# A recommendation model on one core: SyncE brings one field of every odd tile by single rows, ScalarE's queue sends the sums, and the prologue's table pieces are split in another order

## The chip, the cores and the metric

One core of a Trainium2 chip. The time is the device time of one execution of the whole kernel in microseconds; less is better. TensorE, VectorE, ScalarE, GpSimd and SyncE are called PE, DVE, ACT, POOL and SP, as the profile does.

## The reference

For 2048 samples, 32 sparse fields of 6250 rows of 64 floats, all float32:

```python
emb = tables[jnp.arange(F)[None, :], sparse]          # 2048 x 32 x 64
Lz = jnp.einsum('bfe,dfe->bd', emb, Wz) + bz
inner = jnp.einsum('bie,bje->bij', emb, emb)
Lp_inner = jnp.einsum('bij,dij->bd', inner, Wpi) + bpi
s = emb.sum(axis=1)
outer = s[:, :, None] * s[:, None, :]
Lp_outer = jnp.einsum('bij,dij->bd', outer, Wpo) + bpo
L1 = Lz + Lp_inner + Lp_outer + B1
h = jnp.tanh(jnp.concatenate([L1, dense], axis=1) @ W1 + b1)
h = jnp.tanh(h @ W2 + b2)
out = (h @ W3 + b3)[:, 0]
```

## The kernel before

The batch is cut into 16 tiles of 128 samples. Each engine has an order of its own written out by hand, and the engines meet at semaphores only. The first two tiles (0 and 1) stand alone, then a loop runs over pairs of tiles, and the last two stand alone again.

**Gathering.** A tile's 32 field slots come in four quarters of eight. Thirty slots are gathered by POOL, one indirect DMA a slot (128 rows of 256 bytes), into `emb[:, parity, slot, :]`, which has two buffers by parity of the tile; a gather of tile t waits until PE has transposed the same quarter of tile t-2 (`transposed`). The last two slots ("hot" ones, 30 and 31) are not gathered: their whole tables lie in SBUF and PE picks rows by products with one-hot matrices (`fetch_hot`, in three bf16 parts `hot_tab`; for tiles 0 and 1 `fetch_exact` in float32), DVE marks the one-hots (`mark_hot`) and reduces the result into `emb` (`pick_hot`).

**A tile on PE.** PE transposes a quarter (`transposes(t, parity, use, j)`), DVE copies it to `linT` (`quarter_in`), ACT spreads it into `xg` (`spread_quarter`), DVE sums it (`quarter_sum`). `step(t)` runs the transposes of tile t among the contractions of tile b = t-1: `sum_halves`, `grams` (four groups, moved out of PSUM half by DVE `gram_lo` and half by ACT `gram_hi`; group g waits until both moved group g-2), `contract_linear`, `contract_inner`, and of tile t-2: `contract_outer`, the layers. `contract_outer` needs `pairs`, the products of the sums with the rotated sums: ACT copies the sums to `s_twice` (`sums_to_sbuf`), SP stores them to a DRAM scratch, waits, and loads them back rotated in two DMAs (`rotate_sums`), and DVE multiplies (`form_pairs`).

**The prologue.** SP loads all inputs. The two hot tables are split into bf16 parts, 14 pieces (C1 = 7 a table), through four PSUM rooms: ACT casts a whole table (`high_parts`), copies a piece to PSUM (`piece_to_psum`), DVE subtracts (`take_high`), ACT casts (`mid_part`), DVE subtracts (`take_mid`); `split_pieces(lo, hi)` is a loop of them with a lag of two. These pieces stand between the quarters of tile 0 in a written order. PE's `step(1, ...)` starts when tile 0 is all spread and summed (`half_ready`). In that step ACT and DVE also add a mirrored weight (`mirror_to_psum`, `add_mirror`, counted by `wpo_summed`), whose storage is the room of the rotated sums.

Of the kernel before, what the change touches and what calls it, by code (L numbers as in the profile page):

```python
# [14 lines left out]
NQ = 4  # L15
DMA_INC = 16
ROUND = float(3 << 22)


def build_rec(nc, sparse_t, dense_t, tables, wz_t, wpi_t, wpo_a, wpo_b, w1, w2, w3,  # L20
              bias_cols, b3, ident, stack, hot_t, quot_no, rest_no, out):
    F, V, E = tables.shape
    B = out.shape[0]
# [17 lines left out]
    C2 = rest_no.shape[1]  # L41
    HC = C2 * E
    HOT = [F - 1 - n for n in range(NH)]
    COLD = [[c for c in range(j * CQ, (j + 1) * CQ) if c not in HOT] for j in range(NQ)]
# [5 lines left out]
    with ExitStack() as ctx:  # L50
# [22 lines left out]
        dense_y = sb("dense_y", [F + 1, B])  # L73
        dense_sb = dense_y[0:DD, :]
        y_sb = dense_y[F:F + 1, :]
        tanh_warm = sb("tanh_warm", [P, 1])
# [5 lines left out]
        from_end = sb("from_end", [P, NT * F])  # L82
        in_field = sb("in_field", [P, NT * F])
        row_of = raw

        hot_raw = sb("hot_raw", [P, NH, C1, HC])
        hot_tab = sb("hot_tab", [P, NH, 3, C1, HC], BF16)
# [111 lines left out]
        @block.sync  # L199
        def _(sp):  # L200
            sp.dma_start(base_and_raw[:, 0:2 * F], sparse_t[:, 0:2 * F]).then_inc(raw_loaded, DMA_INC)
            sp.dma_start(raw[:, F:], sparse_t[:, 2 * F:]).then_inc(raw_rest_loaded, DMA_INC)
            sp.dma_start(id_sb[:], ident).then_inc(id_loaded, DMA_INC)
            sp.dma_start(stack_sb[:], stack).then_inc(id_loaded, DMA_INC)
            sp.dma_start(bias_sb[:], bias_cols).then_inc(bias_loaded, DMA_INC)
            sp.dma_start(quot_sb[:], quot_no).then_inc(bias_loaded, DMA_INC)
            sp.dma_start(rest_sb[:], rest_no).then_inc(bias_loaded, DMA_INC)
            for n in range(NH):
                sp.dma_start(hot_raw[:, n], hot_t[:, n].rearrange("p (a n) -> p a n", n=HC)).then_inc(
                    hot_loaded, DMA_INC)  # L210
# [11 lines left out]
            def rotate_sums(t):  # L222
                sp.wait_ge(s_ready, t + 1)
                sp.dma_start(s_dram, s_twice[:]).then_inc(s_stored, DMA_INC)
                sp.wait_ge(s_stored, (t + 1) * DMA_INC)
                if isinstance(t, int) and t == 0:
                    sp.wait_ge(wpo_summed, SUM_STEPS)
                for h in range(2):
                    chunks = NR - h
                    src = bass.AP(tensor=s_dram.tensor, offset=h * TB,  # L230
                                  ap=[[TB, E], [2 * TB, chunks], [1, TB]])
                    sp.dma_start(s_rot[h * E:(h + 1) * E, 0:chunks, :], src).then_inc(rot_loaded, DMA_INC)

            rotate_sums(0)
            with sp.Fori(1, NT - 1) as t:
                rotate_sums(t)
            sp.wait_ge(s_ready, NT)
            sp.dma_start(s_dram, s_twice[:]).then_inc(s_stored, DMA_INC)
            sp.wait_ge(s_stored, NT * DMA_INC)
            for r, (lo, hi) in enumerate(ROUNDS):  # L240
                for h in range(2):
                    chunks = min(hi, NR - h) - lo
                    src = bass.AP(tensor=s_dram.tensor, offset=(h + 2 * lo) * TB,
                                  ap=[[TB, E], [2 * TB, chunks], [1, TB]])
                    sp.dma_start(s_rot[h * E:(h + 1) * E, lo:lo + chunks, :], src).then_inc(round_loaded[r], DMA_INC)
            sp.wait_ge(y_ready, 1 + NT)
            sp.dma_start(out.rearrange("(a n) -> a n", a=1), y_sb).then_inc(out_stored, DMA_INC)
            sp.wait_ge(out_stored, DMA_INC)

        @block.gpsimd  # L250
        def _(pool):
            for t in range(NT):
# [3 lines left out]
                for j in range(NQ):  # L256
                    if t >= 2:
                        pool.wait_ge(transposed, quarter(t - 2, j))
                    for c in COLD[j]:
# [238 lines left out]
        def _(dve):  # L498
# [59 lines left out]
            def divide_hot():  # L558
# [18 lines left out]
                                            ALU.is_equal).then_inc(rest_ready, 1)  # L577
                dve.wait_ge(rest_ready, 3 * NH + 2)

            def next_quotients(t):  # L580
                nc.vector.tensor_copy(quot_now[:], hot_quot[:, :, bass.ds(t, 1)].rearrange("p n a -> p (n a)")).then_inc(
                    quot_ready, 1)
# [75 lines left out]
            def step(t, parity, first=False, last=False):  # L658
# [16 lines left out]
                if not first:  # L675
                    form_pairs(b)
                quarter_in(t, parity, 1)
                if first:
                    form_pairs(b)
                if not last:  # L680
                    mark_hot(t + 1)
                quarter_sum(t, parity, 0)
                quarter_sum(t, parity, 1)
                if last:
                    quarter_in(t, parity, 2)
                    quarter_sum(t, parity, 2)
# [8 lines left out]
                    bias_l1(b)  # L695
                quarter_sum(t, parity, 3)

            divide_hot()
# [23 lines left out]
            take_mid(PIECES - 2)  # L722
            take_mid(PIECES - 1)
            dve.wait_ge(bias_step, 3)

            step(1, 1, first=True)
# [13 lines left out]
        def _(act):  # L740
# [54 lines left out]
            def bias_upper_l1():  # L795
                act.wait_ge(l1_turned, NT)
                nc.scalar.activation(l1[:, 1, :], s_bank[:, 1, :], ACT.Identity,
                                     bias=l1_bias[:, 1:2]).then_inc(upper_l1_ready, 1)

            def tanh1(t):  # L800
                act.wait_ge(layer1_done, t + 1)
                bank = ps_last if isinstance(t, int) and t == NT - 1 else ps_mlp
# [13 lines left out]
            def step(t, parity, first=False):  # L816
                b, x = t - 1, t - 2
                sums_to_sbuf(b)
                gram_hi(b, 0)
                for g in range(1, NQ):  # L820
                    if first:
                        mirror_to_psum(2 * g - 2, 2 * g)
# [2 lines left out]
                    gram_hi(b, g)  # L825
                if first:
                    mirror_to_psum(2 * NQ - 2, SUM_STEPS)
                if not first:
                    tanh2(x)
                    store_y(x)  # L830
# [17 lines left out]
            split_pieces(13, PIECES)  # L848
# [84 lines left out]
```

## Time and profile before

| what | us |
|---|---|
| median of three runs (lowest, highest) | 643.99 (643.88, 644.79) |
| the profiled execution, device time | 644.85 |
| its span, first to last instruction | 643.0 |
| PE busy | 601.3 (94%) |
| POOL busy | 453.4 (71%) |
| DVE, ACT busy | 390.6 (61%), 350.5 (55%) |

POOL's busy time counts the descriptor writing of a gather, not the 0.3 us between two of them. The time between issue and landing of a DMA is not busy time of the queue that issued it. Some matmul ends are modelled, so a busy PE is not PE at its peak.

### The profile page before, as it was taken

The numbers are of one execution on the slowest core, as the hardware profiler recorded it, in microseconds if no ns is written. First come the engines' busy times: TensorE is split into PE (matmuls) and PEld (weight loads), VectorE is DVE, ScalarE is ACT, GpSimd is POOL, SyncE is SP. The second block draws the span as 40 slices with busy tenths as digits, with TensorE's granted clock in tenths as the row PEclk, the third lists the DMA queues.
The fourth block names the chain that finished last, engine by engine and source line by source line (L and its number), as shares of the span: only waits on it lengthen the run. The fifth ranks groups of instructions, "written<-read, shape, count | busy, mean of one in ns | idle before, by whom it ended". The sixth has DMA issues, their size and how long they took to land.

```text
span 643.0 us, 10544 instructions
## 1 busy us (share of the span) xinstructions
PE 601.3 (94%) x3684; PEld 458.7 (71%) x3684; DVE 390.6 (61%) x905; ACT 350.5 (55%) x889; POOL 453.4 (71%) x484
## 2 busy tenths in 40 slices
PE   1983679999999999999999999999999999999997
PEld 1433558778786877878786877868786877868875
DVE  6467755748475665748475665747565665847370
ACT  0676715637464645737464554737464564736661
POOL 6777777777777777777777777777777777777300
PEclk9985899999999999999999999999999999999999
DMA  8963463636373643737373553636373543637230
GB/s 262 402 144 32 50 72 36 89 31 95 27 97 27 86 39 37 87 26 98 26 98 27 61 64 31 93 26 97 26 98 27 68 56 31 95 27 99 16 73 2
DMA packets 54682, 46.24 MB, mean 72 GB/s; under 512 B 9443, under 2 KB 46195, under 8 KB 53875
## 3 DMA queue, kind: packets, MB, share of 16 engines
q0 software_dynamic: 15360, 15.76, 29.0%
q1 hardware_dynamic: 39300, 30.21, 21.6%
q8 instruction: 11, 0.18, 0.1%
q14 instruction: 11, 0.09, 0.1%
HBM read 44.87 MB, written 1.06 MB: 71 GB/s over the span
## 4 chain that ended last, share of the span: by engine, by line
PE 86%; ACT 4%; DVE 4%; DMA 3%; issue 2%; SPq 1%; DVEq 0%
PE ps_l L324 19%; PE ps_g L358 17%; PE ps_l L304 16%; PE ps_g L297 10%; PE ps_l L312 8%; PE ps_t L275 4%; PE ps_mlp L383 3%; DMA hot_raw<-hot_t 2%; PE ps_mlp L380 2%; ACT gram L489 2%; ACT xg L750 2%; DMA rot_pairs<-s_scratch 1%; PE s_bank L282 1%; PE ps_g L350 1%; PE ps_mlp L390 1%
## 5 line engine op out<-in xcount | busy, mean ns | idle before, releaser
L260 POOL DMA_INDIRECT emb<-tables,base_and_raw x480 | 453.2, 944 | 149.3 <-issue 144.8
L750 ACT COPY xg<-linT 64x256 f32<-64x256 f32 x256 | 162.6, 635 | 148.4 <-DVE linT L612 145.4
L489 DVE COPY gram<-ps_g 32x64 f32<-32x64 f32 x512 | 136.5, 267 | 43.2 <-PE ps_g L297 36.6
L489 ACT COPY gram<-ps_g 32x64 f32<-32x64 f32 x512 | 137.7, 269 | 31.9 <-PE ps_g L297 26.2
L304 PE MATMUL ps_l<-wz_sb,linT 128*128 128x256 f32 x512 | 127.0, 392 | 0.0
L324 PE MATMUL ps_l<-wpo_sb,rot_pairs 128*128 128x256 f32 (+1 forms) x544 | 123.2, 382 | 0.0
L358 PE MATMUL ps_g<-hot_tab,one_hot 128*128 128x448 bf16 x588 | 115.8, 352 | 3.5 <-DVE one_hot L590 3.5
L324 PEld LDWEIGHTS ps_l<-wpo_sb,rot_pairs 128*128 128x128 f32 (+1 forms) x544 | 100.8, 190 | 17.8 <-issue 5.3
L304 PEld LDWEIGHTS ps_l<-wz_sb,linT 128*128 128x128 f32 x512 | 94.2, 194 | 16.2 <-issue 3.6
L358 PEld LDWEIGHTS ps_g<-hot_tab,one_hot 128*128 128x128 bf16 x588 | 57.5, 98 | 54.5 <-DVE one_hot L590 3.9
L616 DVE TENSOR_REDUCE s_part<-xg 128x64 f32<-128x512 f32 x64 | 43.5, 681 | 56.8 <-ACT xg L750 56.8
L297 PE MATMUL ps_g<-xg 64*128 64x128 f32 x1024 | 72.1, 286 | 0.2 <-DVE gram L489 0.2
L297 PEld LDWEIGHTS ps_g<-xg 64*128 64x128 f32 x1024 | 62.6, 192 | 9.2 <-issue 6.0
L600 DVE TENSOR_TENSOR picked<-ps_g,rest_mask 128x448 f32<-128x448 f32 x32 | 19.9, 623 | 73.5 <-PE ps_g L358 73.5
L312 PE MATMUL ps_l<-wpi_sb,gram 128*128 128x256 f32 x256 | 58.0, 379 | 0.7 <-ACT gram L489 0.7
L612 DVE COPY linT<-ps_t 128x512 f32<-128x512 f32 x64 | 43.9, 686 | 19.5 <-PE ps_t L275 18.5
L312 PEld LDWEIGHTS ps_l<-wpi_sb,gram 128*128 128x128 f32 x256 | 47.4, 190 | 6.7 <-DVE gram L489 0.9
L275 PE MATMUL ps_t<-id_sb,emb 128*128 128x128 f32 x256 | 39.0, 275 | 7.6 <-DVE wpo_sb L555 5.0
L275 PEld LDWEIGHTS ps_t<-id_sb,emb 128*128 128x128 f32 x256 | 32.1, 143 | 17.3 <-DVE wpo_sb L555 5.4
L632 DVE TENSOR_TENSOR rot_pairs<-rot_pairs,s_bank 128x2048 f32<-128x2048 f32 x15 | 34.2, 2281 | 5.1 <-DMA rot_pairs<-s_scratch 5.1
L604 DVE TENSOR_REDUCE emb<-picked 128x64 f32<-128x448 f32 x32 | 29.7, 927 | 1.1
L793 ACT COPY s_twice<-s_bank 128x128 f32<-128x128 f32 x16 | 4.2, 265 | 46.8 <-PE s_bank L282 46.8
(79 smaller groups left out, 325.1 us busy)
## 6 DMA issues: line engine op xcount, KB each, us to landing
rot_pairs<-s_scratch SPq DMA_DIRECT2D x15, 544.0 KB
emb<-tables,base_and_raw POOLq DMA_INDIRECT x480, 3.3
rot_pairs<-s_scratch SPq DMA_DIRECT2D x15, 512.0 KB
hot_raw<-hot_t SPq DMA_DIRECT2D x2, 1568.0 KB, 10.5
wpo_sb<-wpo_a SPq DMA_DIRECT2D x1, 2176.0 KB, 25.4
rot_pairs<-wpo_b SPq DMA_DIRECT2D x1, 2176.0 KB, 30.9
wz_sb<-wz_t SPq DMA_DIRECT2D x1, 2048.0 KB, 17.6
wpi_sb<-wpi_t SPq DMA_DIRECT2D x1, 1024.0 KB, 20.2
```

Source lines behind the costliest of these rows:

```text
L260: nc.gpsimd.indirect_dma_start(out=emb[:, parity, c, :], out_offset=None, in_=rows, in_offset=bass.IndirectOffsetOnAxis(ap=row_of[:, t * F ...
L275: mm = nc.tensor.transpose(ps_t[:, k, :], emb[:, parity, c:c + 2, :].rearrange("p c e -> p (c e)"), id_sb[:])
L297: mm = nc.tensor.matmul(ps_g[:, g % 2, h * GQ + i, :], x, x, start=True, stop=True)
L304: nc.tensor.matmul(l1_out, linT[:, parity, k, :], wz_sb[:, k, :], start=(k == 0), stop=False)
L312: mm = nc.tensor.matmul(l1_out, gram[:, j, :], wpi_sb[:, j, :], start=False, stop=False)
L324: mm = nc.tensor.matmul(l1_out, pairs[0:k, c, :], wpo_sb[0:k, c, :], start=False, stop=(c == NR - 1))
L358: mm = nc.tensor.matmul(HOT_PS[n], one_hot[:, n, a, :], hot_tab[:, n, part, a, :], start=(a == 0 and part == 0), stop=(a == C1 - 1 and par ...
L489: last = copy(dst, src)
L612: nc.vector.tensor_copy(linT[:, parity, ks, :], ps_t[:]).then_inc(lin_ready, 1)
L616: nc.vector.reduce_sum(s_part[:, j, :], xg[:, parity, :, j * CQ:(j + 1) * CQ], AX_X).then_inc(part_ready, 1)
L632: nc.vector.tensor_tensor(pairs[:, 0:NR - 1, :], s_rot[:, 0:NR - 1, :], ps_s.unsqueeze(1).to_broadcast([P, NR - 1, TB]), ALU.mult)
L750: last = nc.scalar.copy(xg[g * E:(g + 1) * E, parity, :, f0:f0 + KQ], src.rearrange("p k b -> p b k"))
```

## The change

Slot 29 of the odd tiles is no longer gathered by POOL. A new input `sparse_sp` holds its 8 times 128 indices in one row; DVE turns them into row numbers in four operations over one partition, first for tile 1, then for the other seven odd tiles (`number_sp_rows`), in a part of `dense_y`, which is made taller for it. SP loads sixteen row numbers at a time into registers and issues one DMA of one row for each of the 128 samples (`fetch_rows`). PE waits for all of them before it transposes the last quarter of an odd tile. The store and the rotated loads of the sums go from SP's queue to ACT's (`store_sums` after the copy of the sums, `load_rotated` after the first `gram_hi`, in the first step after the mirror); the last tile's stay on SP. In the prologue more pieces precede the spreading copies on ACT and DVE, PE's `fetch_exact(1, 1)` goes ahead of the third transposes, and in the first step DVE's `form_pairs` goes behind `mark_hot` and two sums.

```diff
+SP_SLOT = 29
+SP_LOAD = 16
+SP_SEMS = 4
+    BY_SP = [(), (SP_SLOT,)]
+    COLD = [[[c for c in range(j * CQ, (j + 1) * CQ) if c not in HOT and c not in BY_SP[b]] for j in range(NQ)]
+            for b in range(2)]
...
+            sp.dma_start(sp_raw, sparse_sp).then_inc(sp_raw_loaded, DMA_INC)
             sp.dma_start(id_sb[:], ident).then_inc(id_loaded, DMA_INC)
...
-            rotate_sums(0)
-            with sp.Fori(1, NT - 1) as t:
-                rotate_sums(t)
+            def fetch_rows(u):
+                for k in range(0, P, SP_LOAD):
+                    _, row = nc.values_load_multi_w_load_instructions(
+                        sp_row[0:1, bass.ds(u, 1), k:k + SP_LOAD].rearrange("p a n -> p (a n)"),
...
+                    for i in range(SP_LOAD):
+                        sp.dma_start(emb[k + i:k + i + 1, 1, SP_SLOT, :],
+                                     rows[bass.ds(row[i], 1), :]).then_inc(
+                                         sp_gathered[k * SP_SEMS // P], DMA_INC)
+
+            sp.wait_ge(sp_rows_step, 4)
+            fetch_rows(0)
+            sp.wait_ge(sp_rows_step, 8)
+            with sp.Fori(1, NT // 2) as u:
+                sp.wait_ge(transposed, quarter(u * 2 - 1, NQ - 1))
+                fetch_rows(u)
...
             def transposes(t, parity, use, j):
-                pe.wait_ge(gathered[parity][j], use * len(COLD[j]) * DMA_INC)
+                pe.wait_ge(gathered[parity][j], use * len(COLD[parity][j]) * DMA_INC)
+                if any(c // CQ == j for c in BY_SP[parity]):
+                    for fetched in sp_gathered:
+                        pe.wait_ge(fetched, use * (P // SP_SEMS) * DMA_INC)
...
             fetch_exact(1, 0)
+            fetch_exact(1, 1)
             transposes(0, 0, 1, 2)
-            fetch_exact(1, 1)
             transposes(0, 0, 1, 3)
...
+            def number_sp_rows(lo, hi, done):
...
                 quarter_in(t, parity, 1)
-                if first:
-                    form_pairs(b)
                 if not last:
                     mark_hot(t + 1)
                 quarter_sum(t, parity, 0)
                 quarter_sum(t, parity, 1)
+                if first:
+                    form_pairs(b)
...
             mark_hot(1)
+            number_sp_rows(P, SPN, 4)
             take_high(0)
             take_high(1)
-            split_pieces(2, 4)
+            split_pieces(2, C1)
             quarter_in(0, 0, 0)
             pick_hot(0, 0, 0)
-            split_pieces(4, C1)
+            take_mid(C1 - 2)
+            take_mid(C1 - 1)
             quarter_sum(0, 0, 0)
             quarter_in(0, 0, 1)
             pick_hot(0, 0, 1)
-            split_pieces(C1, 10)
+            take_high(C1)
+            take_high(C1 + 1)
             quarter_sum(0, 0, 1)
+            split_pieces(C1 + 2, 11)
+            pick_hot(1, 1, 0)
+            split_pieces(11, PIECES)
             quarter_in(0, 0, 2)
-            pick_hot(1, 1, 0)
-            split_pieces(10, 13)
+            take_mid(PIECES - 2)
+            take_mid(PIECES - 1)
             quarter_in(0, 0, 3)
...
+            def store_sums(t):
+                act.wait_ge(s_ready, t + 1)
+                act.dma_start(s_dram, s_twice[:]).then_inc(s_stored, DMA_INC)
+            def load_rotated(t):
+                act.wait_ge(s_stored, (t + 1) * DMA_INC)
...
                 sums_to_sbuf(b)
+                store_sums(b)
                 gram_hi(b, 0)
+                if not first:
+                    load_rotated(b)
...
             piece_to_psum(1)
-            split_pieces(2, 4)
+            split_pieces(2, C1)
             spread_quarter(0, 0, 0)
-            split_pieces(4, C1)
+            mid_part(C1 - 2)
+            mid_part(C1 - 1)
+            high_parts(1)
             spread_quarter(0, 0, 1)
-            high_parts(1)
-            split_pieces(C1, 10)
-            spread_quarter(0, 0, 2)
-            split_pieces(10, 13)
-            spread_quarter(0, 0, 3)
-            split_pieces(13, PIECES)
+            piece_to_psum(C1)
+            piece_to_psum(C1 + 1)
+            split_pieces(C1 + 2, PIECES)
             mid_part(PIECES - 2)
             mid_part(PIECES - 1)
+            spread_quarter(0, 0, 2)
+            spread_quarter(0, 0, 3)
```

SP in the changed kernel, where the row fetches of tile 1 begin, behind the input loads (`rows` of the tables into one partition of `emb`, with one register instruction ahead of each, and a load of sixteen registers ahead of sixteen of them):

```order
L231 DMA w_sb<-w 128x1
L232 DMA dense_y<-dense_t 16x2048
L233 DMA b_sb<-b 1x1
L237 TENSOR_LOAD dense_y
L242 ISA
L242 DMA emb<-tables 1x64
```

The last two rows repeat 128 times a fetch, with eight of the loads; before, SP had three DMAs a tile in this place.

ACT in the first pass of the loop, before:

```order
L854 ISA
L792 ISA
L793 COPY s_twice<-s_bank 128x128
L493 ISA
L489 COPY gram<-ps_g 32x2x4x8 x8
L493 REGISTER_ALU
L489 COPY gram<-ps_g 32x2x4x8 x8
```

and in the changed kernel:

```order
L828 ISA
L829 COPY s_twice<-s_bank 128x128
L838 DMA s_scratch<-s_twice 128x128
L511 ISA
L507 COPY gram<-ps_g 32x2x4x8 x8
L841 REGISTER_ALU
L846 DMA rot_pairs<-s_scratch 64x17x128
L846 DMA rot_pairs<-s_scratch 64x16x128
L511 REGISTER_ALU
L507 COPY gram<-ps_g 32x2x4x8 x8
```

The store stands between the copy of the sums and the first group's moves, and the wait for it and both loads stand ahead of the second group's moves.

DVE late in the first step (tile 1), before, behind the mirrored weight:

```order
L612 COPY linT<-ps_t 128x512 x2
L632 TENSOR_TENSOR rot_pairs<-rot_pairs,s_bank 128x2048
L634 TENSOR_TENSOR rot_pairs<-rot_pairs,s_bank 64x128
L590 TENSOR_TENSOR one_hot<-ps_g,quot_sb 128x896 x2
L616 TENSOR_REDUCE s_part<-xg 128x64 x2
```

and in the changed kernel:

```order
L644 COPY linT<-ps_t 128x512 x2
L622 TENSOR_TENSOR one_hot<-ps_g,quot_sb 128x896 x2
L648 TENSOR_REDUCE s_part<-xg 128x64 x2
L664 TENSOR_TENSOR rot_pairs<-rot_pairs,s_bank 128x2048
L666 TENSOR_TENSOR rot_pairs<-rot_pairs,s_bank 64x128
```

The one-hot marks no longer stand behind the products of the sums.

## Rows read from the trace of the kernel before

**Rows 1.** First line of the page: the span.

```profile
span 643.0 us, 10544 instructions
```

**Rows 2.** Waits of PE over the span: us in total, times, longest.

```profile
PE s_bank L282 <- DVE s_half L623: 10.6, 1, 10.6
...
PE ps_g L358 <- DVE one_hot L590: 3.5, 1, 3.5
```

**Rows 3.** Waits of PE from 90 us to the end, the longest.

```profile
PE ps_l L312 <- ACT gram L489: 0.7, 1, 0.7
```

**Rows 4.** Timeline of PE over one tile: start, us, instruction.

```profile
316.86 7.70 PE L324 MATMUL ps_l<-wpo_sb,rot_pairs 128*128 128x256 f32 x34
...
333.22 1.16 PE L297 MATMUL ps_g<-xg 64*128 64x128 f32 x16
...
344.47 4.14 PE L358 MATMUL ps_g<-hot_tab,one_hot 128*128 128x448 bf16 x21
...
353.29 1.03 PE L324 MATMUL ps_l<-wpo_sb,rot_pairs 128*128 128x256 f32 x4
```

**Rows 5.** POOL's gathers, by line: durations, first and last start, and landing.

```profile
L260 POOL DMA_INDIRECT emb<-tables,base_and_raw x480: 940/944/1082, 3.7 to 602.0; - x160
...
DMA to landing us min/median/max: 3.2/3.3/7.9
```

**Rows 6.** Timeline of PE, the last two transposed quarters of tile 15.

```profile
599.01 0.60 PE L275 MATMUL ps_t<-id_sb,emb 128*128 128x128 f32 x4
...
607.07 0.66 PE L275 MATMUL ps_t<-id_sb,emb 128*128 128x128 f32 x4
```

**Rows 7.** Timeline of SP's queue: loads in the prologue, and the last store.

```profile
17.92 3.25 SPq L219 DMA_DIRECT2D dense_y<-dense_t  x1
21.20 0.34 SPq L220 DMA_DIRECT2D b_sb<-b  x1
...
641.27 0.26 SPq L247 DMA_DIRECT2D out<-dense_y  x1
```

**Rows 8.** DMA issues by line: KB each, us from issue to landing.

```profile
base_and_raw<-sparse_t SPq DMA_DIRECT2D x1, 32.0 KB, 1.9
```

**Rows 9.** Timelines of ACT, then of SP's queue, in the same tile.

```profile
325.26 0.27 ACT L793 COPY s_twice<-s_bank 128x128 f32<-128x128 f32 x1 [3.14 <-PE s_bank L282]
326.28 4.47 ACT L489 COPY gram<-ps_g 32x64 f32<-32x64 f32 x16 [0.76 <-PE ps_g L297]
...
325.55 0.33 SPq L224 DMA_DIRECT2D s_scratch<-s_twice  x1
328.43 1.35 SPq L232 DMA_DIRECT2D rot_pairs<-s_scratch  x2
```

**Rows 10.** Timeline of DVE in the same tile: pairs, then one-hots.

```profile
337.92 2.29 DVE L632 TENSOR_TENSOR rot_pairs<-rot_pairs,s_bank 128x2048 f32<-128x2048 f32 x1 [0.45 <-DMA rot_pairs<-s_scratch]
...
341.37 2.08 DVE L590 TENSOR_TENSOR one_hot<-ps_g,quot_sb 128x896 bf16<-128x896 f32 x2
```

**Rows 11.** Timelines of ACT, then of DVE, in the prologue.

```profile
17.09 2.81 ACT L756 CAST hot_tab<-hot_raw 128x3136 bf16<-128x3136 f32 x1 [11.91 <-DMA hot_raw<-hot_t]
...
26.76 2.58 ACT L750 COPY xg<-linT 64x256 f32<-64x256 f32 x4 [4.15 <-DVE linT L612]
...
22.04 0.61 DVE L542 TENSOR_TENSOR hot_tab<-ps_l,hot_tab 128x448 bf16<-128x448 f32 x1
22.57 0.62 DVE L536 TENSOR_TENSOR ps_g<-ps_g,hot_tab 128x448 f32<-128x448 f32 x1
...
26.04 0.69 DVE L612 COPY linT<-ps_t 128x512 f32<-128x512 f32 x1 [2.32 <-PE ps_t L275]
26.64 0.61 DVE L600 TENSOR_TENSOR picked<-ps_g,rest_mask 128x448 f32<-128x448 f32 x1
27.29 0.95 DVE L604 TENSOR_REDUCE emb<-picked 128x64 f32<-128x448 f32 x1
...
57.50 0.57 DVE L623 TENSOR_REDUCE s_half<-s_part 128x64 f32<-128x256 f32 x1
```

More of the change, by code:

```diff
@@ L17, with build_rec @@
 ROUND = float(3 << 22)
-def build_rec(nc, sparse_t, dense_t, tables, wz_t, wpi_t, wpo_a, wpo_b, w1, w2, w3,
+SP_SLOT = 29
+SP_LOAD = 16
+SP_SEMS = 4
+def build_rec(nc, sparse_t, sparse_sp, dense_t, tables, wz_t, wpi_t, wpo_a, wpo_b, w1, w2, w3,
               bias_cols, b3, ident, stack, hot_t, quot_no, rest_no, out):
@@ L43, in build_rec @@
     HOT = [F - 1 - n for n in range(NH)]
-    COLD = [[c for c in range(j * CQ, (j + 1) * CQ) if c not in HOT] for j in range(NQ)]
+    BY_SP = [(), (SP_SLOT,)]
+    COLD = [[[c for c in range(j * CQ, (j + 1) * CQ) if c not in HOT and c not in BY_SP[b]] for j in range(NQ)]
+            for b in range(2)]
     assert C1 * C2 * P >= V and HC <= 512 and all(c // CQ == NQ - 1 for c in HOT)
@@ L72, in build_rec @@
         l1_half = sb("l1_half", [P, 2, DH])
-        dense_y = sb("dense_y", [F + 1, B])
+        dense_y = sb("dense_y", [P, B])
         dense_sb = dense_y[0:DD, :]
@@ L84, in build_rec @@
         row_of = raw
+        SPN = NT // 2 * P
+        sp_raw = dense_y[2 * F:2 * F + 1, 0:SPN].bitcast(I32)
+        sp_from_end = dense_y[2 * F:2 * F + 1, SPN:2 * SPN]
+        sp_row = sp_raw.rearrange("p (u n) -> p u n", n=P)
         hot_raw = sb("hot_raw", [P, NH, C1, HC])
@@ L159, in build_rec @@
         rows_ready = sem("rows_ready")
+        sp_raw_loaded = sem("sp_raw_loaded")
+        sp_rows_step = sem("sp_rows_step")
+        sp_gathered = [sem(f"sp_gathered{i}") for i in range(SP_SEMS)]
         bias_step = sem("bias_step")
@@ L220, in _ @@
             sp.dma_start(b3_sb[:], b3.rearrange("(a n) -> a n", a=1)).then_inc(mlp_loaded, DMA_INC)
[L222 to L232, printed above, removed]
-            rotate_sums(0)
-            with sp.Fori(1, NT - 1) as t:
-                rotate_sums(t)
+            def fetch_rows(u):
+                for k in range(0, P, SP_LOAD):
+                    _, row = nc.values_load_multi_w_load_instructions(
+                        sp_row[0:1, bass.ds(u, 1), k:k + SP_LOAD].rearrange("p a n -> p (a n)"),
+                        engines=[mybir.EngineType.SP], min_val=0, max_val=F * V - 1,
+                        skip_runtime_bounds_check_because="DVE bounds every row number to its field's rows")
+                    for i in range(SP_LOAD):
[8 more added lines that the diff above has]
+                fetch_rows(u)
             sp.wait_ge(s_ready, NT)
@@ L258, in _ @@
                         pool.wait_ge(transposed, quarter(t - 2, j))
-                    for c in COLD[j]:
+                    for c in COLD[parity][j]:
                         nc.gpsimd.indirect_dma_start(
@@ L578, in divide_hot @@
                 dve.wait_ge(rest_ready, 3 * NH + 2)
+            def number_sp_rows(lo, hi, done):
+                dve.wait_ge(sp_raw_loaded, DMA_INC)
+                nc.vector.tensor_scalar(sp_from_end[:, lo:hi], sp_raw[:, lo:hi], 0.0, float(V),
+                                        ALU.is_lt, ALU.mult).then_inc(sp_rows_step, 1)
+                dve.wait_ge(sp_rows_step, done + 1)
+                nc.vector.tensor_scalar(sp_from_end[:, lo:hi], sp_from_end[:, lo:hi],
+                                        float((SP_SLOT % 2 * FH + SP_SLOT // 2) * V), None,
+                                        ALU.add).then_inc(sp_rows_step, 1)
+                nc.vector.tensor_scalar(sp_raw[:, lo:hi], sp_raw[:, lo:hi], float(-V), float(V - 1),
+                                        ALU.max, ALU.min).then_inc(sp_rows_step, 1)
+                dve.wait_ge(sp_rows_step, done + 3)
+                nc.vector.tensor_tensor(sp_raw[:, lo:hi], sp_raw[:, lo:hi], sp_from_end[:, lo:hi],
+                                        ALU.add).then_inc(sp_rows_step, 1)
             def next_quotients(t):
@@ L696, in step @@
                 quarter_sum(t, parity, 3)
+            number_sp_rows(0, P, 0)
             divide_hot()
@@ L720, in _ @@
             quarter_sum(0, 0, 3)
-            split_pieces(13, PIECES)
-            take_mid(PIECES - 2)
-            take_mid(PIECES - 1)
             dve.wait_ge(bias_step, 3)
@@ L798, in bias_upper_l1 @@
                                      bias=l1_bias[:, 1:2]).then_inc(upper_l1_ready, 1)
+            def store_sums(t):
[3 more added lines that the diff above has]
+                act.wait_ge(s_stored, (t + 1) * DMA_INC)
+                for h in range(2):
+                    chunks = NR - h
+                    src = bass.AP(tensor=s_dram.tensor, offset=h * TB,
+                                  ap=[[TB, E], [2 * TB, chunks], [1, TB]])
+                    act.dma_start(s_rot[h * E:(h + 1) * E, 0:chunks, :], src).then_inc(rot_loaded, DMA_INC)
             def tanh1(t):
@@ L827, in step @@
                     mirror_to_psum(2 * NQ - 2, SUM_STEPS)
+                    act.wait_ge(wpo_summed, SUM_STEPS)
+                    load_rotated(b)
                 if not first:
@@ L893 @@
     sparse = np.concatenate([base, sparse], axis=1)
+    sparse_sp = a["sparse"].reshape(B // P, P, F)[1::2, :, SP_SLOT % 2 * (F // 2) + SP_SLOT // 2].reshape(1, -1)
     wz = a["wz"].reshape(D1, 2, F // 2, E).transpose(1, 3, 2, 0).reshape(P, F // 2, D1)
@@ L919 @@
     arrays = {
-        "sparse_t": sparse, "dense_t": a["dense"].T, "tables": a["tables"], "wz_t": wz, "wpi_t": wpi,
+        "sparse_t": sparse, "sparse_sp": sparse_sp, "dense_t": a["dense"].T, "tables": a["tables"], "wz_t": wz, "wpi_t": wpi,
         "wpo_a": wpo_a, "wpo_b": wpo_b, "w1": a["w1"], "w2": a["w2"], "w3": a["w3"],
```

1 line of the change is left out of this document (removed).

## The prediction

> **What bounds the kernel now.** I read the waits of PE first. From 90 us to the end its longest single wait is 0.7 us [rows 3]: through fourteen tiles PE waits for nobody. The waits that matter lie before: 10.6 us for the sums of tile 0, and 3.5 us for the one-hots of tile 2 [rows 2]. Then the timeline of one tile: the outer contraction starts at 316.86 and again at 353.29 [rows 4], so a tile takes 36.43 us of PE, and a microsecond won in the prologue is won at the end, if nothing else becomes late.
>
> The next question is how far others are from being late. POOL's gathers start at 3.7, the last of 480 at 602.0 [rows 5]: (602.0 - 3.7) / 479 = 1.249 us a gather, 37.5 us a tile of thirty. POOL is slower than PE by a microsecond a tile and lives off its early start. For tile 15's third quarter the last gather is the seventh from the end: it starts at 602.0 - 6 x 1.249 = 594.5 and lands 3.3 after its 0.94, at 598.7 [rows 5]; PE transposes that quarter at 599.0 [rows 6]. The spare is 0.3 us. So the old kernel stands at two bounds at once: a prologue gain alone would be worth 0.3 us, and gathers taken off POOL alone would be worth nothing.
>
> **The prologue, term by term.** Before, DVE's first quarter copy is at 26.04 and the sum that frees PE ends at 57.50 + 0.57 = 58.1 [rows 11]. For the changed order I walk both engines, with 0.53 us for each DVE piece operation (22.57 - 22.04), 2.58 for a spread quarter, 2.81 for a table's high cast, 0.6 for a quarter copy or a sum, and 1.5 for a pick (26.64 to 28.24) [rows 11]. The new index load stands ahead of the hot tables on SP and I let them come 0.45 us later (0.34 to 0.39 for an issue and a gap), so the first cast starts at 17.5 instead of 17.09.
> - Seven pieces' high and five mid parts through four rooms, two DVE operations (1.06 us) a piece from 20.9: DVE at 27.3. Quarter 0 is copied until 28.0, 1.3 later than before.
> - ACT: spread 0 to 30.6, two mids to 31.5, second high cast to 34.3, spread 1 to 36.9 (before 37.1). DVE has copied quarter 1 at 33.5, so ACT no longer waits for it.
> - Pieces 7 to 10: DVE at 41.3, pick of tile 1 to 42.8, pieces 11 to 13 to 46.0. PE's third transposes are ready by 43.5 (two exact fetches of 5.4 behind each other), so quarter 2 is copied at 46.6.
> - ACT: spread 2 to 49.3, spread 3 to 51.9. DVE's two mids, quarter 3 (PE at 47.2) and the last pick end at 49.8, under ACT. Last reduction to 52.6, sum to 53.2.
>
> 58.1 - 53.2 = 4.9 us. The bounds of this term: no gain if each hand-over costs as much as before; 11 if ACT never waited. The walk keeps every row's duration, so I take 4.9.
>
> The second prologue term is the one-hot wait. DVE formed pairs behind the rotated loads and only then marked; now it marks first, and PE's fetch follows its inner contraction at once: 3.5 us [rows 2]. The pairs follow, under two fetches of 4.14 us [rows 4], before PE's outer contraction. Sum of the prologue: 8.4 us.
>
> **POOL.** Eight gathers fewer, seven of them ahead of tile 15's third quarter: 7 x 1.249 = 8.7 us, so the room is 8.7 + 0.3 = 9.0 us against 8.4 wanted. It just suffices; if landings grow by 1 us the gain is held at 8.
>
> **DVE's row numbers.** Four operations on 128 and four on 896 elements of one partition. None is wider than 896 elements a lane, which takes about 1 us (341.37's pair of 2.08) [rows 10]; the second four, at most 4.2 us, lie where DVE waited for the first pieces, the first four cost under 1 us ahead of a table load that is later still. Nothing; if that cover is gone, 1 us. PE's four semaphore waits an odd tile stand in its queue ahead of transposes while matmuls run: nothing up to 0.2 us each tile.
>
> **SP's rows: the term that decides.** Call S the time SP needs for 128 rows. It starts behind the last input load, 21.20 + 0.34 = 21.5 [rows 7], and must have landed when PE transposes tile 1's last quarter. That was 0.44 us before the outer contraction, 316.86 - 6 x 36.43 - 0.44 = 97.8, and becomes 89.4. With a landing like the shortest row's, 1.9 us [rows 8], S may be 66. Each later fetch waits until PE has transposed the same quarter two tiles before, so S + 1.9 + 0.6 must fit in 2 x 36.43 = 72.9: S up to 70.4.
> No row shows a DMA with an address in a register. The nearest are one-partition copies: 0.26 and 0.34 us, with 0.03 us to the next issue (17.92 + 3.25 to 21.20) [rows 7]. Lower bound: 128 x 0.29 = 37 us, loads of registers free. Upper: the register instruction as dear as POOL's 0.31 between gathers (1.249 - 0.94), and eight register loads at a landing of 1.9 each: 128 x 0.68 + 15 = 102 us. I take 0.34 + 0.03 + 0.06 = 0.43, since the copy of one element is the nearest shape and the register instruction is like other queue gaps, and half of a landing for a load: 55 + 8 = 63 us. Then SP is in time by 3 us in the first fetch and by 7 in the later ones. If its issues are held by the full queue of weights, as the load at 17.92 was for 3.25 us, the first fetch may lose those 3 us.
>
> The Trainium skill speaks against this. Its page "Runtime: NRT & Kernel Launch", section "Instruction fetch mechanics", puts a register load at some 200 ns a register, even in bulk; by it the loads would be an estimated 8 x 16 x 0.2 = 26 us and S 81, and the kernel slower. Its page "DMA: Bandwidth & Descriptors", section "Latency and other measured facts", gives about 0.6 us as the floor of such a load, an estimate of 5 us a fetch, by which S is 60. No row of before has one, and the pages disagree.
>
> **ACT's DMAs.** Before, SP stored at 325.55 and loaded at 328.43 for 1.35 us [rows 9]. On ACT the store lies in the 0.76 us that it waited for the first group [rows 9]. The loads start when the first group's moves end, 328.5, as the store has landed. ACT then moves the second group at 329.9 to 332.1; PE asks for it at 333.22 [rows 4]: 1.1 us spare. The rotated sums leave at the same time as before. DVE's pairs wait 0.45 us for them; marks follow at 341.37, its first of two ends at 342.4, PE fetches at 344.47 [rows 4, 10]: 2.1 us spare. In the first step they leave when the mirror is added, as before. Nothing, then, with these two covers.
>
> **Sum.** 643.0 [rows 1] - 4.9 - 3.5 = 634.6 span. The profiled execution took 1.85 more than its span and lay 0.9 above the median; against the median 644.0 - 8.4 = 635.6. I say 636, with 0.4 for small stalls.
>
> **Rivals.**
> - SP is too slow. Then PE's last quarter of each odd tile waits, and tile 15's comes at 21.5 + S + 1.9 + 7 (S + 2.5) = 40.9 + 8 S, against 607.07 [rows 6] before. Equal at S = 70.8, 0.55 us a row with all loads shared in; S = 76 gives 649, a total of 686; S = 81 gives 726. For it: no row prices a register address, eight loads are unknown. Against: both short copies leave 0.2 us a row of room. 0.24. This is the rival on the other side.
> - ACT's moves or the pairs come late. If ACT's issues wait for SP's, 0.3 us each, and its landing is later by 0.5, the 1.1 us are used up; 0.5 us of stall in fourteen tiles is 7 us, 643; beyond 0.6 us each the gain is gone. The skill's page "Perfetto Trace Analysis", section "DMA Instruction — HWDGE (DVE, Sync)", has one generator of descriptors that two issuing engines lock in turn, which is this mechanism. In the trace only SP issued such DMAs, so nothing shows it. 0.16, of which 0.03 no change and 0.03 slower.
> - The prologue hands back part: exact fetches at a lower clock, or a hand-over more, leave 3 to 6 us: 639 to 641. 0.05.
> - The forecast, 633 to 638: 0.55.
>
> **Numbers.** 0.2%, 1.3 us, is what a measurement of this kernel can tell. Faster: 0.55 + 0.10 + 0.05 + 0.02 (SP late by less than the gain) = 0.72; within 0.2%: 0.03; slower: 0.25. The range from 633 (POOL's room fully used, and a little by PE's clock after a shorter wait) to 665 (S = 73.4) leaves out some 0.15 above. The likeliest case alone is 633 to 638.
>
> **What would show it.** Right: PE waits for the sum until 53, not 58; no wait for one-hots; PE without waits behind 82; the last gather starting at 592; SP's row issues 0.43 us apart and each fetch done within 66 us. Wrong: PE waiting for rows or gathers at the last quarter of odd tiles (SP), at the fourth gram group for ACT in every tile (ACT's DMAs), or a sum later than 55.

## The result, and the profile after

| | before | changed |
|---|---|---|
| median, us (lowest, highest; 7 runs each) | 644.79 (643.88, 647.58) | 642.01 (640.51, 643.15) |
| ratio to before, 95% interval | | 0.9943 (0.9927 to 0.996) |
| span of the profiled execution | 643.0 | 640.2 |

By the ratio the kernel is 0.57% faster, which is 3.7 us; the two medians of the table lie 2.8 us apart (0.43%). The direction is the forecast one and the time lies in the range, but about 8 us were forecast. The waits of PE say at once which of the prologue's terms came and what took their place (us in total, times, longest):

```profile
PE s_bank L300 <- DVE s_half L655: 5.5, 1, 5.5
...
PE ps_t L293 <- DMA emb<-tables: 2.0, 1, 2.0
```

Against [rows 2] the wait for the sum is down from 10.6 to 5.5, the wait for one-hots is gone, and there is a new one of 2.0 us for `emb<-tables`, SP's rows. The timeline of PE puts them in order:

```profile
19.58 8.14 PE L368 MATMUL ps_g<-hot_raw,xg 128*128 128x448 f32 x14 [4.23 <-DMA hot_raw<-hot_t]
...
55.57 1.09 PE L300 MATMUL s_bank<-s_half,stack_sb 128*128 128x64 f32 x4 [5.49 <-DVE s_half L655]
...
82.06 4.13 PE L376 MATMUL ps_g<-hot_tab,one_hot 128*128 128x448 bf16 x21
...
92.59 0.63 PE L293 MATMUL ps_t<-id_sb,emb 128*128 128x128 f32 x4 [1.99 <-DMA emb<-tables]
93.06 9.39 PE L342 MATMUL ps_l<-wpo_sb,rot_pairs 128*128 128x256 f32 x34
...
131.17 7.70 PE L342 MATMUL ps_l<-wpo_sb,rot_pairs 128*128 128x256 f32 x34
...
167.60 2.76 PE L342 MATMUL ps_l<-wpo_sb,rot_pairs 128*128 128x256 f32 x12
```

and the same places of the kernel before:

```profile
17.11 8.46 PE L350 MATMUL ps_g<-hot_raw,xg 128*128 128x448 f32 x14 [3.42 <-DMA hot_raw<-hot_t]
...
58.22 1.09 PE L282 MATMUL s_bank<-s_half,stack_sb 128*128 128x64 f32 x4 [10.61 <-DVE s_half L623]
...
89.47 4.15 PE L358 MATMUL ps_g<-hot_tab,one_hot 128*128 128x448 bf16 x21 [3.53 <-DVE one_hot L590]
```

The sum comes 58.22 - 55.57 = 2.65 us earlier, though the hot tables land 2.5 us later. The one-hot fetch is 89.47 - 82.06 = 7.41 us earlier: 2.65, the 3.53 of the wait that is gone, and 1.2 because the first step runs shorter. Then 2.0 are lost to the rows, and the outer contraction behind that stop takes 9.39 us and not 7.70, 1.7 more. That leaves 3.7. A tile afterwards takes 167.60 - 131.17 = 36.43 us, as [rows 4]: nothing in the loop changed. The last outer contraction starts at 624.80, against:

```profile
628.33 7.70 PE L324 MATMUL ps_l<-wpo_sb,rot_pairs 128*128 128x256 f32 x34
```

3.53 us earlier, so 0.2 of the 3.7 went in small pieces. The span has 0.7 less of it still (2.8), because in this one execution the last layers ran at a lower clock: 0.58 from 635.0 to the end, and the second layer took 1.16 us, where it took 0.71 in nine of the other ten profiles of this study.

The granted clock shows the price of the stop. Columns are the stretch and its length, busy time of PE, PEld, DVE, ACT and POOL, then PEclk, DMA share and GB/s, of the changed kernel:

```profile
88.00:92.50 4.50, 2.60 (x14) 1.16 (x12) 2.55 (x5) 2.52 (x4) 3.50 (x4) 1.00 0.35 27
92.60:97.00 4.40, 4.40 (x15) 3.64 (x16) 1.32 (x3) 2.51 (x4) 3.18 (x5) 0.61 0.30 26
```

PE stood 2.0 us before 92.6, and the next 4.4 us ran at 0.61, mostly the lower of its two levels (1.2 of 2.4 GHz). 4.4 x 0.39 = 1.7 us, which is what the contraction lost (9.39 - 7.70).

SP's fetches, by the rows issued in a stretch, the first (load of registers at 23.9) and the third:

```profile
25.33 65.72 SPq L242 DMA_DIRECT2D emb<-tables  x128
...
169.22 62.50 SPq L242 DMA_DIRECT2D emb<-tables  x128
```

and what one load and one row cost, by line (min/median/max, ns):

```profile
L237 SPq TENSOR_LOAD <-dense_y x64: 1132/1146/1353, 23.9 to 588.4; - x64
...
L242 SPq FUSED_REGOPS  x1024: 37/37/51, 25.2 to 595.7; - x171
L242 SPq MOVE emb<-tables x1024: 29/29/42, 25.3 to 595.8; - x171
L242 SPq DMA_DIRECT2D emb<-tables x1024: 224/225/1341, 25.3 to 595.9; - x171
```

SP's own waits for its turn (in total, times, longest):

```profile
SPq L237 <- PE ps_t L293: 40.5, 7, 7.7
```

A later fetch takes 62.5 + 1.15 = 63.6 us and waits some 6 us for its turn (40.5 / 7): in time. The first takes 67.2 (25.33 + 65.72 - 23.9), and it began at 23.9, not 21.5. Some 3.2 of its 3.5 us more lie in its first ten rows, up to 32.6 us: four of them took 0.55 to 1.34 us each instead of 0.225, and no later row of this fetch more than 0.27.

### The profile page after: what moved, and what is told of

Same layout as the page of the kernel before. It is cut to its first block, busy times and chain, and to the rows that moved or that the text cites. A ratio compares the mean times of both kernels' runs of the same rounds, so it can differ in the third digit from the quotient of the medians.

```text
span 640.2 us, 13739 instructions
## 1 busy us (share of the span) xinstructions
PE 599.7 (94%) x3684; PEld 458.8 (72%) x3684; DVE 395.4 (62%) x913; ACT 351.0 (55%) x889; POOL 446.4 (70%) x476
## 4 chain that ended last, share of the span: by engine, by line
PE 83%; SPq 11%; issue 3%; ACT 2%; DMA 0%; DVE 0%
PE ps_l L342 19%; PE ps_l L322 17%; PE ps_g L376 16%; PE ps_g L315 9%; PE ps_l L330 8%; SPq L242 6%; PE ps_t L293 4%; PE ps_mlp L401 3%; PE ps_mlp L398 2%; SPq L237 2%; SPq L231 2%; ACT gram L507 1%; PE s_bank L300 1%; PE ps_mlp L408 1%; PE ps_mlp L351 1%
## 5 line engine op out<-in xcount | busy, mean ns | idle before, releaser
L275 POOL DMA_INDIRECT emb<-tables,base_and_raw x472 | 446.2, 945 | 146.8 <-issue 142.8
L507 ACT COPY gram<-ps_g 32x64 f32<-32x64 f32 x512 | 137.8, 269 | 33.1 <-PE ps_g L315 18.9
L322 PE MATMUL ps_l<-wz_sb,linT 128*128 128x256 f32 x512 | 125.3, 388 | 0.0
L342 PE MATMUL ps_l<-wpo_sb,rot_pairs 128*128 128x256 f32 (+1 forms) x544 | 124.9, 386 | 0.0
L342 PEld LDWEIGHTS ps_l<-wpo_sb,rot_pairs 128*128 128x128 f32 (+1 forms) x544 | 102.3, 192 | 18.0 <-issue 5.3
L829 ACT COPY s_twice<-s_bank 128x128 f32<-128x128 f32 x16 | 4.2, 265 | 49.8 <-PE s_bank L300 49.8
```

The lines of the kernel that those rows point to most:

```text
L275: nc.gpsimd.indirect_dma_start(out=emb[:, parity, c, :], out_offset=None, in_=rows, in_offset=bass.IndirectOffsetOnAxis(ap=row_of[:, t * F ...
L322: nc.tensor.matmul(l1_out, linT[:, parity, k, :], wz_sb[:, k, :], start=(k == 0), stop=False)
L342: mm = nc.tensor.matmul(l1_out, pairs[0:k, c, :], wpo_sb[0:k, c, :], start=False, stop=(c == NR - 1))
L507: last = copy(dst, src)
```

## The experiments

Ratios are to the kernel before, measured beside each. Its medians there were 645.3 to 645.7.

### The first fetch by POOL

```diff
-            sp.wait_ge(sp_rows_step, 4)
-            fetch_rows(0)
...
-                    for c in COLD[parity][j]:
+                    for c in COLD[parity][j] + ([SP_SLOT] if t == 1 and SP_SLOT // CQ == j else []):
```

PE's counts of gathers and rows are changed to match.

> The changed kernel, but POOL gathers slot 29 of tile 1 as before and SP starts with tile 3. Theory (the first fetch comes 2.0 us late, and the stop costs 1.7 us more by the lower clock of the outer contraction that follows): no wait of PE for rows, that contraction at 7.7 us instead of 9.4, 3.7 us less than the changed kernel, some 638.3 us. Rival (the lower clock belongs to that place in the program and not to the stop): only 2.0 us less, 640. Rival (POOL, now with seven gathers off and not eight, holds the end): PE waits for gathers of tile 15 and 640 or more.

Measured: 637.57 us, ratio 0.9871 (0.9847 to 0.9894). From 90 us on the longest wait of PE is as before the change; then the outer contraction in its timeline, and the same stretch with the granted clock (1.00):

```profile
PE ps_l L330 <- ACT gram L507: 0.8, 1, 0.8
```

```profile
90.71 7.70 PE L342 MATMUL ps_l<-wpo_sb,rot_pairs 128*128 128x256 f32 x34
```

```profile
90.70:98.30 7.60, 7.60 (x36) 6.20 (x34) 3.87 (x7) 2.69 (x5) 5.77 (x7) 1.00 0.29 26
```

The contraction is at 7.70 again, at full clock. So the late fetch cost 3.7 us in the traces: its wait of 2.0, and 1.7 for the clock after the stop. The medians differ by 4.4. Of the other 0.7, 0.2 is a sum that came earlier in this execution (55.33 for 55.57); the rest is not accounted for, and the two medians come from different groups of runs. Both rivals fall.

### The index load behind the hot tables

```diff
-            sp.dma_start(sp_raw, sparse_sp).then_inc(sp_raw_loaded, DMA_INC)
             sp.dma_start(id_sb[:], ident).then_inc(id_loaded, DMA_INC)
...
                     hot_loaded, DMA_INC)
+            sp.dma_start(sp_raw, sparse_sp).then_inc(sp_raw_loaded, DMA_INC)
             sp.dma_start(wz_sb[:], wz_t).then_inc(wz_loaded, DMA_INC)
```

DVE's first row numbers move behind the one-hots.

> The changed kernel, but the new index load is issued behind the two hot table loads, and DVE's small row numbers stand behind the one-hots. Theory (the extra load ahead of the hot tables moved their landing from 17.1 to 19.6 us, by meeting the first gathers): hot tables at 17 us and the sum of tile 0 at 53 instead of 55.4; the row fetch then starts earlier too, so up to 2.0 to 2.5 us less, 640. Rival (the landing of the hot tables varies by itself): landing anywhere between 17 and 20, the median within 0.5 us of the changed kernel, 642.

Measured: 642.55 us, ratio 0.9938 (0.9916 to 0.996), no better than the change. The timeline of PE tells why:

```profile
16.84 7.36 PE L368 MATMUL ps_g<-hot_raw,xg 128*128 128x448 f32 x14 [3.03 <-DMA hot_raw<-hot_t]
...
53.05 1.09 PE L300 MATMUL s_bank<-s_half,stack_sb 128*128 128x64 f32 x4 [5.50 <-DVE s_half L655]
...
92.58 1.09 PE L293 MATMUL ps_t<-id_sb,emb 128*128 128x128 f32 x4 [3.70 <-DMA emb<-tables]
```

The tables land at 16.8 and the sum is used at 53.05: the first half of the theory holds to the tenth. But the transposes still start at 92.58. Of the 2.5 us that the sum is earlier, 0.8 goes in a longer first step (53.05 to 80.34, 27.3 us for 26.5), and 1.7 in a longer wait for rows, 3.7 us for 2.0. The second half fell: SP began its fetch at 21.3, 2.6 earlier, and still ended at 91.3.

```profile
22.73 22.53 SPq L242 DMA_DIRECT2D emb<-tables  x33
...
22.73 68.57 SPq L242 DMA_DIRECT2D emb<-tables  x128
```

33 rows took 22.5 us, where the changed kernel needed 19.6 for as many. The slow rows start sooner, but they end at the same time: up to 32.9 us the ten rows issued took 0.9 us each in the median, and none behind them more than 0.27. So something that lasts until 32 or 33 us holds SP's rows, whenever the fetch starts.

### Thirty-two and eight registers a load

```diff
-SP_LOAD = 16
+SP_LOAD = 32
```

(and `+SP_LOAD = 8` in the other).

> The changed kernel with thirty-two registers a load: four loads a fetch in place of eight. Theory (a load costs 1.15 us whatever it brings): a fetch is 4.6 us shorter, the first is in time, 3.7 us less than the changed kernel, 638.3. Rival (a load costs by the register, 0.07 us each): a load takes 2.3 us, the fetch is as long as before, 642.

> The changed kernel with eight registers a load: sixteen loads a fetch. Theory (fixed cost of a load): a fetch is 9.2 us longer, 75.7 us, more than the 70.4 us that fit between two odd tiles; PE waits at the last quarter of every odd tile, 9 us for the first and 5 for each of seven more, 680 to 690 us. Rival (cost by the register): 642. Rival (SP's fetch is hidden in any case): 642 with SP's waits gone.

Measured: thirty-two 638.10 us, ratio 0.9878 (0.9855 to 0.9901); eight 644.55 us, 0.9982 (0.9965 to 0.9998). The loads, of thirty-two, then of eight, and with eight the waits of SP and of PE:

```profile
L237 SPq TENSOR_LOAD <-dense_y x32: 2024/2035/2133, 23.1 to 575.0; - x32
```

```profile
L237 SPq TENSOR_LOAD <-dense_y x128: 684/691/842, 24.4 to 598.9; - x128
```

```profile
SPq L237 <- PE ps_t L293: 20.5, 7, 5.0
...
PE ps_t L293 <- DMA emb<-tables: 4.5, 1, 4.5
```

Neither theory's cost is right: 0.69, 1.15 and 2.04 us for 8, 16 and 32 registers lie on a line of 0.24 us fixed and 0.056 a register. Eight registers made the later fetches 3.4 us longer (67.0 us, and SP's total wait fell from 40.5 to 20.5), which its room of 6 us hid entirely, and only the first fetch cost, 4.5 us of wait and not 2.0: the 680 to 690 that I expected was wrong for my price of a load, and these runs never came to the point at which the loop is late. Thirty-two registers won 1.3 us on a later fetch (SP's total wait grew from 40.5 to 49.8 us over seven of them), and the first took 65.4 us for 67.2. In that execution the tables also landed 0.9 us sooner (18.7), so SP began at 23.1 for 23.9. Both together are 2.6 us, the rows were in time, and the whole 4 us came back in the median of six runs; how much of it the edit alone brings is not separated from the earlier start. Between 638.1 and 644.6 us lie 5.2 us of a single fetch's end: its last row was issued by 88.5 with thirty-two, by 93.7 with eight.

### The prologue alone

The DVE, ACT and PE orders of the changed kernel's prologue in the kernel before; thirty gathers a tile, sums on SP:

```diff
             fetch_exact(1, 0)
+            fetch_exact(1, 1)
             transposes(0, 0, 1, 2)
-            fetch_exact(1, 1)
```

and the piece and pair lines of the diff above.

> The kernel before with the changed prologue orders alone (pieces, exact fetch, pairs behind the marks); thirty gathers a tile on POOL, sums on SP. Theory (POOL is the second bound, 0.3 us behind): PE is 7 to 8 us early at the first outer contraction, waits for gathers late in the program, and ends at the old time less 0.3 us, or up to 2 us later by lower clock after the stops: 644 to 647. Rival (POOL is no bound, its gathers have more room): 637.

Measured: 643.41 us, ratio 0.9971 (0.9955 to 0.9987): 1.9 us less by the ratio, more than the 0.3 that I gave it and far less than the prologue's 8.

```profile
88.55 7.70 PE L324 MATMUL ps_l<-wpo_sb,rot_pairs 128*128 128x256 f32 x34
...
568.80 0.65 PE L275 MATMUL ps_t<-id_sb,emb 128*128 128x128 f32 x4 [1.57 <-DMA emb<-tables,base_and_raw]
...
597.09 0.66 PE L275 MATMUL ps_t<-id_sb,emb 128*128 128x128 f32 x4 [0.46 <-DMA emb<-tables,base_and_raw]
```

The waits of PE have it as one row:

```profile
PE ps_t L275 <- DMA emb<-tables,base_and_raw: 6.0, 8, 1.6
```

The outer contraction starts at 88.55, 9.7 us earlier than before, and late in the program PE gives most of it back, waiting for gathers. POOL's gathers bound the end, as the prediction said. But the spare is larger than 0.3: PE transposed tile 15's third quarter at 597.09 here and at 599.01 before [rows 6], so the gathers left it 1.9 us. The last gather of that quarter started at 594.60 and had landed 2.5 us later, where I had counted 3.3 + 0.94 = 4.2. Of this, 0.94 was counted twice: the very last gather started at 602.09 and let PE go at 605.44, 3.35 later, so the 3.3 us of [rows 5] run from the start of the instruction. Why the other landed 0.8 us sooner than that, no run here shows.

### The old prologue with the rest of the change

> The changed kernel with the old prologue orders: SP's rows, ScalarE's sums and the new index load stay. Theory (PE is the bound and its loop is as before; rows are in time; the hot tables land 2 us later for the index load): 645 to 647, no faster than before. Rival (rows or sums on other queues bring something by themselves): under 643.

The edit is the reverse of the last. Measured: 646.12 us, ratio 1.0007 (0.9989 to 1.0025). SP's rows and ScalarE's sums bring nothing by themselves, within the interval (0.7 us less to 1.6 more), and the late tables are part of that: they landed at 18.9, so the old pieces started 1.8 us later, though the sum is used only 0.6 later:

```profile
18.93 7.24 PE L368 MATMUL ps_g<-hot_raw,xg 128*128 128x448 f32 x14 [3.60 <-DMA hot_raw<-hot_t]
...
58.84 1.09 PE L300 MATMUL s_bank<-s_half,stack_sb 128*128 128x64 f32 x4 [11.40 <-DVE s_half L655]
```

### The sums on ScalarE's queue alone

```diff
                 sums_to_sbuf(b)
+                store_sums(b)
                 gram_hi(b, 0)
+                if not first:
+                    load_rotated(b)
```

> The kernel before with the store and the rotated loads of the sums on ScalarE's queue alone. Theory (its 1.1 us of room at the second gram group hides the issues): no change, within 0.5 us of the kernel before. Rival (ScalarE's moves come late): 1 to 7 us more, with waits of PE for gram.

Measured: 645.58 us, ratio 1.0002 (0.9982 to 1.0021). ACT's timeline in one tile, where [rows 9] had a row of sixteen moves and SP's issues:

```profile
326.42 2.34 ACT L474 COPY gram<-ps_g 32x64 f32<-32x64 f32 x8 [0.76 <-PE ps_g L282]
328.55 1.32 ACTq L795 DMA_DIRECT2D rot_pairs<-s_scratch  x2
329.98 4.40 ACT L474 COPY gram<-ps_g 32x64 f32<-32x64 f32 x16 [1.22 <-issue]
```

The second group starts at 329.98, where 329.9 was worked out; PE did not wait.

### The two mends together

> Both earlier edits together: POOL gathers slot 29 of tile 1, and the index load stands behind the hot tables. Theory: the hot tables land at 17 us and the sum of tile 0 comes at 53; with no row fetch in the way the first outer contraction starts at 89 us, 1.6 us before the run in which POOL alone took the first slot: 636.0 us. Rival (POOL's gathers of tile 15's third quarter, 1.2 us ahead in that run, now hold the end): the same 637.5, with a wait of PE for a gather.

The edits are those of the first two experiments. Measured: 636.52 us, ratio 0.9861 (0.9834 to 0.9888), the fastest here. The sum is used at 53.09, and the contraction follows without a stop:

```profile
53.09 1.09 PE L300 MATMUL s_bank<-s_half,stack_sb 128*128 128x64 f32 x4 [5.94 <-DVE s_half L655]
...
88.96 7.70 PE L342 MATMUL ps_l<-wpo_sb,rot_pairs 128*128 128x256 f32 x34
```

The longest wait from 90 us to the end is again 0.8 us, for a gram move, and the list has none for a gather. But the second bound is reached, as the rival had it: tile 15's third quarter is transposed 589.80 - 586.21 = 3.59 us behind the start of the inner contraction, where it was 3.46 in the kernel before and in the changed one. The last gather of that quarter started at 587.35, 2.45 us earlier, as it was 2.5 in the run with the prologue alone, where PE waited for it. So it probably costs 0.1 us here, and by this a still earlier prologue would win nothing with these gathers.

### The outer weights behind the first rows

To the run with the late index load:

```diff
-            sp.dma_start(wpo_sb[:], wpo_a).then_inc(wpo_loaded, DMA_INC)
-            sp.dma_start(wpo_mirror, wpo_b).then_inc(wpo_loaded, DMA_INC)
...
+                    if isinstance(u, int) and k + SP_LOAD == 32:
+                        sp.dma_start(wpo_sb[:], wpo_a).then_inc(wpo_loaded, DMA_INC)
+                        sp.dma_start(wpo_mirror, wpo_b).then_inc(wpo_loaded, DMA_INC)
```

> The run with the index load behind the hot tables, and the two loads of the outer weights (4.35 MB) moved on SP behind the first 32 rows of the first fetch. Theory (the first fetch is 3.5 to 6.5 us longer than the later ones of 63.6 us because its first rows wait in a queue full of weights): the first 33 rows take less than 19 us where they took 22.5, the fetch ends before 88 us, PE has no wait for rows and the first outer contraction starts at 89: 636.5 us. Rival (rows are slow there for another reason, as cold code or the index load): the first fetch still ends at 91, 642. Rival (the weights come too late): PE or ScalarE waits for them, over 640.

Measured: 638.82 us, ratio 0.99 (0.9881 to 0.992).

```profile
18.55 14.74 SPq L240 DMA_DIRECT2D emb<-tables  x32
...
35.57 46.83 SPq L240 DMA_DIRECT2D emb<-tables  x96
```

With less queued ahead, SP is through its input loads at 12.3 instead of 21.2 and waits only for DVE's row numbers, until 17.2. None of the first 32 rows takes more than 0.29 us, together 14.7, and the fetch ends at 82.4. The index load and the code of the rows are as in the run before, so that rival falls: the slow rows come from the two outer weights ahead of them in the queue. But the moved 4.35 MB now pass beside the gathers of tile 0, and PE waits for one of those:

```profile
50.38 1.11 PE L294 MATMUL ps_t<-id_sb,emb 128*128 128x128 f32 x4 [7.98 <-DMA emb<-tables,base_and_raw]
...
56.38 1.08 PE L301 MATMUL s_bank<-s_half,stack_sb 128*128 128x64 f32 x4 [4.88 <-DVE s_half L656]
```

The sum is used 3.3 us later than with the late index load alone (56.38 for 53.05), which is why it stands 2.3 us behind the 636.5 expected. That the gather was late for the weights, and not for another reason, is argued from the order and not isolated.

## Why the prediction was right and wrong

**The bounds.** Right: PE sets the loop and POOL's gathers stand close behind. With the new prologue and old gathers 1.9 us are won, with old prologue and new gathers none; both together win 3.7 in the change as it is, and 8 or 9 once the first fetch is not late. Mis-sized: "The spare is 0.3 us"; it was 1.9, by 0.94 counted twice and a landing 0.8 us shorter than the median one. That changed nothing in the forecast, since the room only grew.

**The prologue walk.** "58.1 - 53.2 = 4.9 us": the walk took 53.2 - 17.5 = 35.7 us from the landing of the tables, and the trace has 55.42 (54.84 + 0.58) - 19.56 = 35.9 (timelines of ACT, then of DVE):

```profile
19.56 2.81 ACT L792 CAST hot_tab<-hot_raw 128x3136 bf16<-128x3136 f32 x1 [14.00 <-DMA hot_raw<-hot_t]
...
54.84 0.58 DVE L655 TENSOR_REDUCE s_half<-s_part 128x64 f32<-128x256 f32 x1
```

That is not luck: counted from the landing, the end of each spread quarter on ACT comes within 0.2 us of the walk. Its start was wrong. This is the first step that failed: "I let them come 0.45 us later (0.34 to 0.39 for an issue and a gap)". The hot tables were issued 0.3 us later (4.32 for 4.02) and came 2.5 us later. The five profiles with the index load in front have them at 18.7 to 19.6, the six without at 16.8 to 17.3. A load of 4 KB was priced by its issue, and the landing of 3.1 MB moved by five times that. In the first 10 us the DMA engines moved 142 GB/s, and 180 before. Why a load that short does it (the first gathers begin at the same time) no run here settles.

**One-hots.** Right: 3.5 us, all of it. To it came 1.2 us that I had not counted: the first step took 26.5 us, not 27.7 (the rows below are a little wider), with the clock at 0.87 and 0.77:

```profile
55.50:82.00 26.50, 19.90 (x128) 17.20 (x129) 17.60 (x46) 17.93 (x49) 19.98 (x22) 0.87 0.52 66
...
58.20:86.00 27.80, 22.44 (x128) 18.77 (x128) 14.74 (x43) 17.77 (x49) 21.09 (x23) 0.77 0.54 68
```

PE had stood 5.5 us ahead of it, and 10.6 before, but that is not enough for a reason: behind the same 5.5 us the step took 27.3 us with the late index load (clock 0.78) and 27.4 with thirty-two registers (0.78). So part of these 1.2 us belongs to this execution, and no run here shows what decides it.

**SP's rows.** "I take 0.34 + 0.03 + 0.06 = 0.43 ...: 55 + 8 = 63 us": a later fetch measures 63.6, and it is in time by 6 us where 7 was said. The total is partly luck: of the 0.43 us a row (63.6 less eight loads of 1.15, over 128) the issue is 0.225 and not 0.34, the register instructions are 0.066, and 0.13 lie between instructions where 0.03 was taken. So the rival "SP is too slow" did not come in the loop. The second step that failed is "Then SP is in time by 3 us in the first fetch". It began 2.4 us late, behind input loads that were held as long as the hot tables were late (the one issued at 17.92 in [rows 7] goes at 20.45), and took 3.5 us more than a later one, because its rows share the queue with the weights; the text named 3 us as possible and left them out of the sum. The account is 3.0 of room, less 2.4, less 4.2 (67.2 for 63), plus 1.2 (PE asked at 90.6, not 89.4) and 0.4 (1.5 us from the last issue to PE's start, not 1.9): 2.0 us of wait. The likeliest cases had no place for this; "SP late by less than the gain" had a chance of 0.02. The Trainium skill's page "Runtime: NRT & Kernel Launch", section "Instruction fetch mechanics", has some 200 ns a register, and it speaks of loads from HBM: this trace has 72 with sixteen (1.15 / 16), from SBUF. The Trainium skill's page "DMA: Bandwidth & Descriptors", section "Latency and other measured facts", has a floor of about 0.6 us, and the traces do not contradict it: the shortest load, of eight registers, took 0.68. But the estimate of 5 us a fetch that the prediction made from it is too low: a load of sixteen took 1.15, eight of them 9.2.

**The price of a stop.** The forecast had no term for it, the third step that failed. 2.0 us of wait cost 3.7 in the trace. The addition differs from stop to stop: 1.7 us behind this one, 1.5 behind the 3.7 us with the late index load, 2.5 behind the 4.5 us with eight registers (from the transposes to the end of the contraction, against 90.27 to 98.41 in the first run), and none behind the 3.5 us for one-hots in the kernel before, where the clock stayed at 1.00 and the fetch took 4.15 us. Behind the same wait in the run with the sums on ScalarE alone it took 5.83.

**ScalarE's DMAs.** Right: nothing, shown by itself.

**Sum.** 8.4 forecast; 2.2 less for the sum (the tables), 1.2 more for the shorter first step, 3.7 less for the late fetch and its clock gives 3.7; the trace has 3.53 at the last outer contraction, and the ratio 3.7. With the late tables and the late first fetch both taken away, one kernel takes 636.5, where 636.0 was forecast for the change as it is.

## What to carry to other kernels

A term of a few microseconds that decides by being in time or late is not priced by its expected value: put its room (here 3 us) beside every small delay ahead of it, in the same queue above all, before it is called hidden. A small DMA placed ahead of a critical large one should be costed by the landing of the large one, here 2.5 us, not by its own issue of 0.3. And a bound that sits close behind another needs both changes in one kernel: each alone measured 0 and 1.9 us here, together 3.7, and 8 to 9 without the late fetch.

## What the runs showed of the hardware

- A load of 8, 16 or 32 registers from one partition of SBUF on SP: 0.69, 1.15, 2.04 us. A DMA of one 256-byte row at an address in a register: 0.225 us, with two register instructions of 0.037 and 0.029, some 0.43 us from one to the next.
- With two loads of 2.2 MB each ahead in the same queue, four of the first ten row DMAs took 0.55 to 1.34 us to issue, all before 32.6 us. With these two loads behind the first 32 rows, none of the 32 took more than 0.29.
- A stop of PE of 2.0 us was followed by 4.4 us at a granted clock of 0.61; without the stop the same place ran at 1.00. A stop of 3.5 us in the kernel before was followed by 1.00.
- On ACT, a DMA issue can run beside copies that stand ahead of it: in the changed kernel's timeline of ACT the first of the two issues lies beside copies that end at 324.78 (323.90 + 0.88), and the last copy of the group, at 324.79, beside the second.

```profile
323.89 0.59 ACTq L846 DMA_DIRECT2D rot_pairs<-s_scratch  x1
323.90 0.88 ACT L507 COPY gram<-ps_g 32x64 f32<-32x64 f32 x3
...
324.79 0.27 ACT L507 COPY gram<-ps_g 32x64 f32<-32x64 f32 x1
```
